# Pre-norm attention with a routed layer on one core: steps of the attention loop placed anew, x loaded straight to its lasting place, first statistics in groups

## The chip, the core and the metric

The kernel runs on one NeuronCore of a Trainium2 chip. Its engines are PE (TensorE, matmuls; PEld is its weight load), DVE (VectorE), ACT (ScalarE), POOL (GpSimd) and SP (SyncE, which here only issues DMAs). They run their own instruction streams and meet at semaphores. The metric is the device time of one execution in microseconds; lower is better.

## The reference

x has 32 batches of 256 rows of 128 numbers, float32. The layer norms have no weights.

```python
x = x + attn(_layernorm(x), wq, wk, wv, wo, bo)        # 16 heads of depth 8, softmax over 256 keys
x = x + ffn(_layernorm(x), router_w, w_fc, w_proj, shared_fc, shared_proj)

# ffn, on flat = x of 8192 rows
logits = flat @ router_w.T                              # 8 experts
topk_p, topk_i = jax.lax.top_k(softmax(logits), 2)
combine[arange(T)[:, None], topk_i] += topk_p / topk_p.sum(-1, keepdims=True)
for e in range(E):
    out = out + _mlp(flat, w_fc[e], w_proj[e]) * combine[:, e:e + 1]   # relu, square, d_ff 512
out = out + _mlp(flat, shared_fc, shared_proj)
```

## The kernel before

Each engine's program is written by hand, and so is its order. The attention is a software pipeline over steps t from -3 to 33, each engine looping over t and, inside a step, over 16 slots h, one for each head. In step t, PE makes for batch t+2 the transpose of the normalised x (`xnT_use`, L617) and the q and k projections (`project_qk`, L624 and L625); for batch t+1 the v projection (L632); for batch t the scores of head h (L643), of which DVE takes the row maxima (`row_max`, L1050); for batch t-1 the transpose of the maxima (`maxT`, L653, "mT"); for batch t-2 the transposed scores (L666), of which ACT takes the exponentials (L877), and the products with v (`pv`, L677, four groups n of four heads in two key halves k); for batch t-3 the turning of the attention output (`oT`, L689), its transpose (`concT_use`, L705) and the output projection (`project_o`, L712, "wo"); for batch t-4 the transpose of the second normalised x (`xn2T_use`, L697) and the router (`route`, L723).

The small matrices all share one PSUM bank, `ps_shared`, used in the fixed order xnT, v, mT, xn2T, concT, wo; each use ends with a copy by ACT (or the residual by DVE, L1085), which counts `shared_free` up. Scores have three banks, transposed scores two. Products, turned outputs and q and k share other banks.

q and k are split into three bfloat16 parts, since the scores are sums over six products of parts: ACT takes the high part (`q_hi`, L863), DVE subtracts it (`qk_left`, L1045, in slot 13), ACT takes the middle part (`qk_mid`, L916), POOL the low one (`qk_lo`, L563). SP stores the parts to DRAM in six transfers (L431, L434), and in the next step, once they have landed, loads them back in another layout in four (L413), for the scores of the step after. Two small transfers (L422) put the maxima beside q.

x comes batch by batch, 128 KB each, into a ring of eight places (`x_in`, L383). DVE takes its statistics (`stats_in`, L1024, slot 10, and `mean_variance`, L1038, slot 11, for batch t+3), POOL normalises it (L527 to L533) and adds bo to x in place (L556). The residual (L1085) adds the attention and writes `x1_all`, which lasts to the end. Second statistics (L1031) and the second normalising follow, and POOL scatters the rows to slots in DRAM (L544, four indirect DMAs per batch).

Routing is done for groups of four batches, in 30 small DVE instructions (links) whose places `LINK_SLOT` sets: in a cycle of four steps, twelve lie in the first, seventeen in the second, one at the start of the third. The steps with t = 8, 12, ... begin such a cycle. PE counts in the second (L732 to L737).

After the loop come the shared and the routed perceptron on PE, in tiles of 512 rows, and the sums.

## Time and profile before

| | us |
|---|---|
| median of 3 runs | 965.12 (964.37 to 965.25) |
| the profiled execution | 964.48 |
| its span, first to last instruction | 962.8 |
| PE busy, at a mean granted clock of 0.946 | 882.2 |
| DVE busy | 740.9 |
| ACT busy | 579.8 |
| POOL busy | 510.1 |

Busy times are those of recorded instructions; matmuls are pipelined and their ends modelled, so PE's busy time is not work at its peak. The granted clock is the share of full speed that the chip grants TensorE: 1.00 is 2.4 GHz and 0.50 is 1.2 GHz. Where two instructions of an engine follow at once, a row's duration overlaps the next start a little; the time that an instruction takes of a full engine is read from start to start.

### The profile page before, as it was taken

What the parts mean: (1) busy time and instruction counts of PE and PEld (TensorE: products, weight loads), DVE (VectorE), ACT (ScalarE), POOL (GpSimd) and SP (SyncE); (2) the same over time, 40 slices, a digit from 0 to 9 for tenths busy, and PEclk for the clock granted to TensorE, in tenths of its full rate; (3) what the DMA queues carried; (4) which work ended last, traced back from release to release, by engine and by line L of the source; (5) the groups of instructions that cost most, each with busy time, mean ns of one, the idle gap of its engine ahead of it and who ended that gap; (6) DMA issues with size and microseconds to landing.
All of it is one profiled execution on the core that took longest, in us unless ns stands there. A gap on an engine that the chain in (4) does not pass through costs nothing.

```text
span 962.8 us, 22324 instructions
## 1 busy us (share of the span) xinstructions
PE 882.2 (92%) x7696; PEld 571.1 (59%) x7696; DVE 740.9 (77%) x1786; ACT 579.8 (60%) x1164; POOL 510.1 (53%) x657
## 2 busy tenths in 40 slices
PE   2789999999898999999989988999999999999995
PEld 1334444444443444444434347799999999999985
DVE  2779989899998898989998437777777777777673
ACT  2157877687776777867777643345555454545541
POOL 5132433466665665656653426505555555555497
PEclk9569999899999999999999769899999999999998
DMA  5646354545454545453542002525555554554286
GB/s 124 140 91 146 98 121 106 125 117 137 120 133 118 136 121 133 116 138 101 147 109 63 26 12 75 172 66 166 156 156 169 146 173 147 166 150 143 65 276 218
DMA packets 108692, 123.28 MB, mean 128 GB/s; under 512 B 13798, under 2 KB 81510, under 8 KB 108582
## 3 DMA queue, kind: packets, MB, share of 16 engines
q1 hardware_dynamic: 99494, 102.70, 40.6%
q0 software_dynamic: 9088, 19.15, 6.4%
q8 instruction: 64, 1.05, 0.5%
q14 instruction: 46, 0.38, 0.1%
HBM read 69.91 MB, written 51.00 MB: 126 GB/s over the span
## 4 chain that ended last, share of the span: by engine, by line
PE 70%; DVE 12%; issue 5%; POOL 5%; ACT 4%; DMA 2%; SPq 1%; POOLq 0%; DVEq 0%
PE ps_o L677 13%; PE ps_s L643 11%; PE ps_s L801 10%; DVE neg_max L1050 6%; PE ps_st L817 6%; PE ps_o L817 5%; PE ps_turn L817 5%; PE ps_st L801 3%; PE ps_turn L689 2%; PE ps_shared L632 2%; POOL row_place L598 2%; PE ps_shared L712 2%; DVE qk_place L1045 2%; PE ps_shared L783 2%; PE ps_o L723 2%
## 5 line engine op out<-in xcount | busy, mean ns | idle before, releaser
L1050 DVE TENSOR_REDUCE neg_max<-ps_s 128x2 f32<-128x512 f32 x512 | 342.1, 684 | 62.6 <-PE ps_s L643 57.3
L877 ACT ACTIVATE prob_place<-ps_st 128x512 f32<-128x512 f32 x512 | 293.4, 600 | 68.7 <-PE ps_st L666 64.8
L643 PE MATMUL ps_s<-k_place,place 48*128 48x256 bf16 x1024 | 192.0, 286 | 36.7 <-DVE neg_max L1050 20.4
L589 POOL DMA_INDIRECT pair_rows<-x_place,mark_row x156 | 149.7, 960 | 140.9 <-DVE mark_row L1237 76.9
L666 PE MATMUL ps_st<-place,k_place 51*128 51x256 bf16 x1024 | 190.6, 283 | 2.4 <-ACT prob_place L877 2.4
L677 PE MATMUL ps_o<-prob_place,v_aug 128*32 128x256 f32 x2048 | 174.0, 414 | 0.7 <-ACT prob_place L877 0.7
L945 ACT ACTIVATE k_place<-prob_place 128x512 f32<-128x512 f32 x148 | 93.2, 631 | 124.4 <-DVE prob_place L1220 116.1
L643 PEld LDWEIGHTS ps_s<-k_place,place 48*128 48x128 bf16 x1024 | 63.9, 96 | 154.0 <-DVE neg_max L1050 96.0
L544 POOL DMA_INDIRECT slot_rows<-row_place,choice_row x128 | 126.0, 984 | 38.6 <-issue 31.8
L1220 DVE TENSOR_SCALAR prob_place<-ps_s 128x512 f32<-128x512 f32 x165 | 113.5, 691 | 10.2 <-PE ps_s L801 5.4
L527 POOL TENSOR_TENSOR rstd<-mv,eps_sb 128x2 f32<-128x2 f32 x64 | 12.7, 198 | 199.3 <-DVE mv L1038 196.1
L801 PE MATMUL ps_s<-xT_parts,fc_parts 128*128 128x512 f32 x351 | 90.2, 401 | 0.0
L945 ACT ACTIVATE prob_place<-prob_place 128x512 f32<-128x512 f32 x72 | 45.4, 631 | 58.5 <-DVE prob_place L1220 54.1
L677 PEld LDWEIGHTS ps_o<-prob_place,v_aug 128*32 128x32 f32 x2048 | 41.5, 111 | 59.1 <-issue 37.0
L666 PEld LDWEIGHTS ps_st<-place,k_place 51*128 51x128 bf16 x1024 | 62.0, 95 | 14.1 <-ACT prob_place L877 9.9
L801 PEld LDWEIGHTS ps_s<-xT_parts,fc_parts 128*128 128x128 f32 x351 | 63.1, 189 | 11.6
L563 POOL TENSOR_TENSOR qk_place<-qk_place 128x512 bf16<-128x512 f32 x32 | 37.0, 1156 | 56.6 <-ACT qk_place L916 56.6
L1210 DVE TENSOR_TENSOR fc_parts<-place,fc_parts 128x512 fp32r<-128x512 f32 x39 | 27.0, 692 | 44.5 <-ACT fc_parts L936 44.5
L817 PE MATMUL ps_o<-place,prob_place 128*128 128x128 f32 x416 | 48.6, 275 | 0.0
L817 PE MATMUL ps_turn<-place,k_place 128*128 128x128 f32 x416 | 48.6, 275 | 0.0
L817 PE MATMUL ps_st<-place,k_place 128*128 128x128 f32 x416 | 48.6, 275 | 0.0
L817 PEld LDWEIGHTS ps_turn<-place,k_place 128*128 128x128 f32 x416 | 47.5, 192 | 0.1
(163 smaller groups left out, 1451.1 us busy)
## 6 DMA issues: line engine op xcount, KB each, us to landing
k_parts<-qk_place SPq DMA_DIRECT2D x96, 128.0 KB
place<-q_parts SPq DMA_DIRECT2D x64, 192.0 KB, 3.8
k_place<-k_parts SPq DMA_DIRECT2D x64, 192.0 KB, 4.3
place<-slot_rows SPq DMA_DIRECT2D x39, 272.0 KB, 3.3
place<-in_w_fc SPq DMA_DIRECT2D x39, 256.0 KB, 3.1
place<-in_w_proj SPq DMA_DIRECT2D x39, 256.0 KB, 2.7
row_place<-pair_rows SPq DMA_DIRECT2D x32, 256.0 KB, 3.4
q_parts<-qk_place SPq DMA_DIRECT2D x32, 192.0 KB
```

The lines of the kernel that those rows point to most:

```text
L544: pool.indirect_dma_start(out=slot_rows, out_offset=bass.IndirectOffsetOnAxis(choice_row[:, b // U % 2, r, at:at + 1], 0), in_=rows[:, b % ...
L563: pool.tensor_tensor(qk_parts[:, b % 2, 2, :, :], qk_rest[:, :, :], qk_parts[:, b % 2, 1, :, :], ALU.subtract).then_inc(qk_lo_ready, 1)
L589: pool.indirect_dma_start(out=pair_rows, out_offset=bass.IndirectOffsetOnAxis(mark_row[:, j % V, q:q + 1], 0), in_=y[:, j % V, q, :], in_o ...
L643: done = pe.matmul(ps_s[S_BANK[h]][:, q, :], q_stack[part, b % U, h // 2, q * P:(q + 1) * P], k_stack[part, b % U, h // 2, :], start=True, ...
L666: done = pe.matmul(ps_st[h % 2][:, k, :], k_stack[part, b % U, g // 2, k * P:(k + 1) * P], q_stack[part, b % U, g // 2, :], start=True, st ...
L677: last = pe.matmul(ps_o[32 * j:32 * j + 32, 0:S], v_aug[:, b % U, k, 4 * g + j, second:second + 2, :].rearrange("p a c -> p (a c)"), probs ...
L801: last = pe.matmul(ps_h[f][:, :], weights, xT_parts[:, b % V, a, :], start=n == 0, stop=n == len(PRODUCTS) - 1)
L817: last = pe.matmul(ps_y[b % V][:, q, :], hid[b % V][:, f, q * P:(q + 1) * P], proj_sb[:, f, :] if j is None else proj[:, j % V, f, :], sta ...
L877: act.activation(probs[:, other(h) % 8, :, :], ps_st[h % 2][:, :, :], ACT.Exp, scale=SCALE).then_inc(exp_done, 1)
L945: act.activation(hid[b % V][:, f, :], relu[:, f % 2, :], ACT.Square).then_inc(hid_done, 1)
L1050: dve.tensor_reduce(neg_max[:, b % 2, :, h], ps_s[S_BANK[h]][:, :, :], AX.X, ALU.max, negate=True).then_inc(max_done, 1)
L1220: dve.tensor_scalar(relu[:, f % 2, :], ps_h[f][:, :], 0.0, None, ALU.max).then_inc(relu_done, 1)
```

## The change

PE's order inside a slot is turned round: the scores come first, the products with v behind them, then the small pieces, whose slots a table gives. q and k are projected in different slots.

```diff
+    AT = {"xnT": 0, "v": 3, "oT": 4, "mT": 5, "xn2T": 7, "concT": 9, "route": 10, "count": 10, "wo": 12, "q": 12, "k": 14}
+    PV_AT = [(5, 7), (9, 10), (13, 15), (1, 2)]
```

Before, the slots were xnT 0, v 3, oT 4, mT 5, xn2T 7, concT 8, wo 10, route and count 10, q and k 12, and pv (5, 6), (9, 10), (13, 14), (1, 2). ACT's copies follow an exponential instead of going ahead of it; q_hi stands in slot 14 and qk_mid in slot 1 of the next step. On DVE the row maximum comes first in its slot, qk_left stands in slot 0 of the next step, split_max in slots 1 to 4, the residual in 12, second statistics in 13 and 14.

x is loaded in eleven groups straight into `x1_all`, and its statistics are taken by groups. An entry of the table is the step of its statistics, the first batch and the one behind the last:

```diff
+    X_GROUPS = [(-3, 0, 1), (-3, 1, 2), (-2, 2, 6), (-1, 6, 18), (0, 18, 20), (1, 20, 22),
+                (2, 22, 24), (3, 24, 26), (4, 26, 28), (5, 28, 30), (6, 30, B)]
...
-        y = x_place[:, 0:V * Q * D].rearrange("p (n q d) -> p n q d", n=V, q=Q)
+        y = sb("y", [P, V, Q, D])
...
+            def load_group(n):
+                _, first, last = X_GROUPS[n]
+                sp.dma_start(x1_all[:, first:last, :, :], x_batches(first, last)).then_inc(x_loaded[n], 16)
...
+            load_group(2)
             sp.wait_ge(consts_ready, 4)
...
-                if t + 4 >= 2:
-                    load_x(t + 4)
+                for n in range(3, len(X_GROUPS)):
+                    if X_GROUPS[n][0] == t + 1:
+                        load_group(n)
```

On POOL the reciprocal root is taken by groups, and the order of a step is another:

```diff
+            def rstd_in(n):
+                _, first, last = X_GROUPS[n]
+                wait(pool, mv1_ready, last)
+                pool.tensor_tensor(rstd1[:, first:last, :], mv1[:, first:last, :, 1], eps_sb[:, 0:last - first, :],
+                                   ALU.add).then_inc(eps1_added, 1)
+                wait(pool, eps1_added, n + 1)
+                pool.tensor_tensor(rstd1[:, first:last, :], rstd1[:, first:last, :], minus_half[:, 0:last - first, :],
+                                   ALU.pow).then_inc(rstd1_ready, 1)
...
             for t in range(FIRST, DRAIN):
+                for n in range(len(X_GROUPS)):
+                    if X_GROUPS[n][1] == t + 3:
+                        rstd_in(n)
+                normalise_in(t + 3)
+                normalise_out(t - 3)
+                qk_lo(t + 2)
                 scatter(t - 10)
-                normalise_in(t + 3)
-                qk_lo(t + 2)
-                normalise_out(t - 3)
```

On DVE the statistics of a group stand one batch to a slot:

```diff
+            def group_stats(n, part):
+                _, first, last = X_GROUPS[n]
+                for b in range(first, last):
+                    if (b - first) % H == part:
+                        stats_in(b)
+                    if b > first and (b - first) % H == part:
+                        mean_variance_in(b - 1)
+                    if b == last - 1 and (b - first) % H == part:
+                        mean_variance_in(b)
```

On DVE, at the end of step 14 and the start of step 15 (L1045 is qk_left, L1050 the row maximum, L1031 and L1038 statistics, L1059 the first piece of split_max), before:

```order
L1050 TENSOR_REDUCE neg_max<-ps_s 128x2 [waits scores_done]
L1031 BN_STATS stats<-x_all 128x6 [waits mv2_ready,shared_free]
L1031 BN_STATS stats<-x_all 128x6
L1050 TENSOR_REDUCE neg_max<-ps_s 128x2 [waits scores_done]
L1045 TENSOR_TENSOR qk_place<-ps_turn,qk_place 128x512 [waits qk_lo_ready,qk_hi_ready]
L1050 TENSOR_REDUCE neg_max<-ps_s 128x2 [waits scores_done] x3
L1038 BN_AGGR mv<-stats 128x2 [waits xn2_ready,stats2_done]
L1038 BN_AGGR mv<-stats 128x2
L1059 CAST m_parts<-neg_max 128x2x2x8 [waits mT_done,max_done]
L1050 TENSOR_REDUCE neg_max<-ps_s 128x2 [waits scores_done]
```

and now, at the same place (L1089 is qk_left, L1094 the row maximum, L1075 and L1082 statistics, L1103 split_max):

```order
L1094 TENSOR_REDUCE neg_max<-ps_s 128x2 [waits scores_done]
L1075 BN_STATS stats<-x_all 128x6 [waits mv2_ready,shared_free]
L1075 BN_STATS stats<-x_all 128x6
L1094 TENSOR_REDUCE neg_max<-ps_s 128x2 [waits scores_done]
L1082 BN_AGGR mv<-stats 128x2 [waits xn2_ready,stats2_done]
L1082 BN_AGGR mv<-stats 128x2
L1094 TENSOR_REDUCE neg_max<-ps_s 128x2 [waits scores_done] x2
L1089 TENSOR_TENSOR qk_place<-ps_turn,qk_place 128x512 [waits qk_lo_ready,qk_hi_ready]
L1094 TENSOR_REDUCE neg_max<-ps_s 128x2 [waits scores_done]
L1103 CAST m_parts<-neg_max 128x2x2x8 [waits mT_done,max_done]
```

qk_left has moved behind the row maximum of head 0 of the next step, and the aggregate of the second statistics ahead of the step's end.

On PE, from xn2T (L697) to the scores of head 9 of a step, before:

```order
L697 MATMUL ps_shared<-ident,row_place 128x128
L643 MATMUL ps_s<-k_place,place 128x256 [waits exp_done,max_done]
L666 MATMUL ps_st<-place,k_place 128x256
L643 MATMUL ps_s<-k_place,place 128x256
L666 MATMUL ps_st<-place,k_place 128x256
L705 MATMUL ps_shared<-ident,conc 128x128 [waits conc_ready,shared_free]
L705 MATMUL ps_shared<-ident,conc 128x128
L643 MATMUL ps_s<-k_place,place 128x256 [waits exp_done,max_done]
```

and now, where L722 is xn2T, L668 and L691 are the scores, L702 the products with v and L730 concT:

```order
L722 MATMUL ps_shared<-ident,row_place 128x128
L668 MATMUL ps_s<-k_place,place 128x256 [waits exp_done,max_done]
L691 MATMUL ps_st<-place,k_place 128x256
L668 MATMUL ps_s<-k_place,place 128x256
L691 MATMUL ps_st<-place,k_place 128x256
L668 MATMUL ps_s<-k_place,place 128x256 [waits exp_done,max_done]
L691 MATMUL ps_st<-place,k_place 128x256
L668 MATMUL ps_s<-k_place,place 128x256
L691 MATMUL ps_st<-place,k_place 128x256
L702 MATMUL ps_o<-prob_place,v_aug 32x256 [waits exp_done]
L702 MATMUL ps_o<-prob_place,v_aug 32x256 x3
L730 MATMUL ps_shared<-ident,conc 128x128 [waits conc_ready,shared_free]
```

concT now has the scores of two heads and a group of products between itself and xn2T, where it had the scores of one head.

## Rows read from the trace of the kernel before

**Rows 1.** The page, first part: engine, busy us, share of the span, instructions.

```profile
PE 882.2 (92%) x7696; PEld 571.1 (59%) x7696; DVE 740.9 (77%) x1786; ACT 579.8 (60%) x1164; POOL 510.1 (53%) x657
```

**Rows 2.** Stretches, qk_left to qk_left: bounds, length, busy by engine, clock, DMA, GB/s.

```profile
175.51:194.10 18.59, 17.01 (x156) 7.68 (x152) 14.27 (x36) 11.91 (x26) 9.68 (x14) 0.82 0.45 110
...
225.05:241.43 16.38, 14.97 (x176) 7.14 (x172) 15.54 (x50) 12.36 (x28) 9.86 (x14) 1.00 0.51 124
...
322.21:337.44 15.23, 14.54 (x160) 6.74 (x156) 13.60 (x33) 12.04 (x27) 9.81 (x15) 1.00 0.50 133
337.44:353.16 15.72, 14.87 (x164) 6.88 (x160) 15.02 (x43) 12.55 (x29) 10.14 (x15) 1.00 0.53 130
353.16:371.01 17.85, 16.42 (x176) 7.49 (x172) 15.63 (x50) 12.35 (x28) 9.85 (x14) 0.90 0.48 115
371.01:387.00 15.99, 14.21 (x156) 6.59 (x152) 14.02 (x37) 11.73 (x26) 9.55 (x14) 1.00 0.51 127
```

**Rows 3.** PE's timeline in step 15: start, duration, line, idle before it and releaser.

```profile
261.17 0.64 PE L677 MATMUL ps_o<-prob_place,v_aug 128*32 128x256 f32 x8
261.74 0.71 PE L632 MATMUL ps_shared<-wv_sb,qk_place 128*128 128x128 f32 x4
262.39 0.28 PE L643 MATMUL ps_s<-k_place,place 48*128 48x256 bf16 x1
...
263.20 0.66 PE L689 MATMUL ps_turn<-ident,o_sb 128*128 128x128 f32 x4 [0.20 <-ACT o_sb L884]
...
266.60 0.44 PE L705 MATMUL ps_shared<-ident,conc 128*128 128x128 f32 x2
...
272.95 0.27 PE L643 MATMUL ps_s<-k_place,place 48*128 48x256 bf16 x1 [0.15 <-ACT prob_place L877]
...
274.31 0.44 PE L617 MATMUL ps_shared<-ident,qk_place 128*128 128x128 f32 x2
274.68 0.28 PE L643 MATMUL ps_s<-k_place,place 48*128 48x256 bf16 x1
```

**Rows 4.** DVE's timeline in the same step.

```profile
259.96 0.59 DVE L1059 CAST m_parts<-neg_max 128x32 bf16<-128x32 f32 x1
...
261.81 0.17 DVE L1065 CAST m_parts<-m_rest 128x32 bf16<-128x32 f32 x1
...
268.60 0.47 DVE L1024 BATCH_NORM_STATS2 stats<-x_place 128x6 f32<-128x128 f32 x2
...
269.83 0.24 DVE L1038 BATCH_NORM_AGGREGATE mv<-stats 128x2 f32<-128x6 f32 x2
```

**Rows 5.** qk_lo on POOL, SP's store and load issues (timeline), and the loads' landing (L413).

```profile
259.36 1.16 POOL L563 TENSOR_TENSOR qk_place<-qk_place 128x512 bf16<-128x512 f32 x1 [1.61 <-ACT qk_place L916]
...
262.02 1.51 SPq L434 DMA_DIRECT2D k_parts<-qk_place  x3
265.05 0.33 SPq L413 DMA_DIRECT2D place<-q_parts  x1
...
266.35 0.42 SPq L413 DMA_DIRECT2D k_place<-k_parts  x1
...
DMA to landing us min/median/max: 2.9/4.2/5.7
```

**Rows 6.** Half-microsecond stretches with PE's busy time and the granted clock.

```profile
290.50:291.00 0.50, 0.29 (x4) 1.00 0.00 0
...
291.50:292.00 0.50, 0.50 (x8) 0.50 0.10 32
```

**Rows 7.** DMA in the ramp (length, clock, DMA share, GB/s), and the first scores' wait.

```profile
8.00:9.00 1.00, 1.00 1.09 256
...
11.00:12.00 1.00, 1.00 0.88 318
...
27.22 0.55 PEld L643 LDWEIGHTS ps_s<-k_place,place 48*128 48x128 bf16 x6 [8.94 <-DMA k_place<-k_parts]
```

More of the change, by code:

```diff
@@ L45, in build, with x_group @@
     U = 4
-    XR = 8
     RR = 12
     FIRST, DRAIN = -3, B + 2
+    X_GROUPS = [(-3, 0, 1), (-3, 1, 2), (-2, 2, 6), (-1, 6, 18), (0, 18, 20), (1, 20, 22),
+                (2, 22, 24), (3, 24, 26), (4, 26, 28), (5, 28, 30), (6, 30, B)]
+    WIDEST = max(last - first for _, first, last in X_GROUPS)
+    def x_group(b):
+        return [first <= b < last for _, first, last in X_GROUPS].index(True)
     GQ = U * QB
@@ L333, in build, with x_batches @@
         x_rows = x.rearrange("b s d -> (b s) d")
-        def x_batch(b):
-            return x_rows[b * S:(b + 1) * S, :].rearrange("(p q) d -> p q d", p=P)
+        def x_batches(first, last):
+            return x_rows[first * S:last * S, :].rearrange("(b p q) d -> p b q d", p=P, q=QB)
         def chunk_rows(t, c):
@@ L1251, in step @@
             def step(t):
[L1252 removed]
+                on = {d: 0 <= t + d < B for d in (1, 0, -1, -3)}
                 if t == 1:
@@ L1258, in step @@
                 for h in range(H):
+                    if on[0]:
+                        row_max(t, h)
                     for g, n in links_at(t, h):
                         link(g, n)
-                    if h < 4 and on[-1]:
-                        split_max(t, h)
+                    if h == 0 and on[1]:
+                        qk_left(t - 1)
+                    if 1 <= h < 5 and on[-1]:
+                        split_max(t, h - 1)
                     if h == 5 and on[-3]:
```

202 lines of the change are left out of this document (100 added, 102 removed).

## The prediction, made before the changed kernel was run

> **What bounds the kernel now.** I read the page's busy shares first [rows 1], then a table of stretches, one attention step each, cut at the qk_left subtraction of DVE (L1045) [rows 2], then one such step instruction by instruction on PE and DVE [rows 3, 4], then the way of q and k through DRAM [rows 5].
>
> The attention loop runs to about 560 us and the routed layer takes the rest; the change leaves the layer's code alone, so the time hangs on the loop. The step table shows four kinds of step, in a cycle that the routing links make: 15.23 us without links (call it D), 15.72 with twelve links on DVE (A), 16.38 or 17.86 with seventeen (B), 15.98 behind it (C) [rows 2]. In D PE is recorded busy 14.54 of 15.23 and DVE 13.60. So neither engine is full, and the reader is to see why the step is still longer than either.
>
> PE's own work in a step I add up from start to start: a group of eight PV instructions takes 0.57 (261.17 to 261.74), v 0.65 (261.74 to 262.39) [rows 3]. Read the same way in that timeline, scores with the transposed scores of a head take 0.33, or 0.22 where the next head follows at once; oT 0.5, mT 0.2, the three pairs of transposes 0.37 each, wo 0.64, the router 0.54, q and k 0.53 each. Twelve heads at 0.33, four at 0.22, eight PV at 0.57, and 4.75 for the rest: about 14.1. The other 1.1 us are gaps: 0.2 in front of oT, which waits for the copy of o (263.20), 0.2 in front of concT, which waits for the xn2T copy that ACT has only just got (266.60), 0.2 in front of head 14, whose bank waits for an exponential that queues behind q_hi (272.95) [rows 3], and some 0.5 in front of heads 1, 10 and 15.
>
> B adds DVE work: 15.63 busy [rows 2]. In three of six B steps, and in one more (175.51 to 194.10, clock 0.82), the granted clock also falls. In the half-microsecond table it is full at 290.50 and 0.50 at 291.50 [rows 6], the lower level, after a stretch in which PE waited several times for DVE's row maxima. That is the difference between 16.38 and 17.86, 1.5 us each, and 2.6 in the long one.
>
> **The change, part by part.**
>
> *PE's order.* The same instructions in other slots. concT stands two heads behind xn2T instead of one, oT a head behind the copy of o, q and k are parted (12, 14), and the small pieces follow a head's scores, so ACT and DVE have their input before PE turns to them. Three heads instead of four follow each other at once, so PE's work becomes 14.2. Walking a D step with these pieces, 0.545 us per exponential and 0.05 for a semaphore, every exponential that PE needs ends 0.1 to 0.5 ahead of its use, at heads 4, 5 and 1 just so. I get 14.3, and take 14.5 for what the walk misses. The bounds are 14.2 (no gap left) and 15.2 (all gaps come back elsewhere). Gain in D: 0.7 us.
>
> *First statistics.* stats_in and its aggregate cost DVE 0.47 and 0.24 in each step [rows 4]. They go to steps -3 to 6, two batches per step from 0 on, and from step 7 on DVE has 0.7 less at most: 12.9 in D, 14.3 in A, 14.9 in B [rows 2]. In D and A this is under PE's 14.2 to 14.5 and worth nothing by itself; in B it is worth nearly its full size. A becomes 14.75 (gain 0.95). B is then 14.2 of PE plus 0.45 for the counting matmuls, against 14.9 of DVE, whose work lies densest around slots 12 to 15; I take 15.5 against 16.37 (0.85), between 14.9 and 16.4.
>
> *qk_left.* It moves from slot 13 to behind head 0 of the next step, ahead of qk_mid on ACT (head 1), qk_lo on POOL (now behind normalise_out), six stores, four loads, and the scores of the step after. Before: qk_lo starts 259.36 and takes 1.16, the last store is issued by 263.53, the loads leave from 265.05 to 266.77, land a median 4.2 later (2.9 to 5.7) and so by 270.6, and head 0 of the next step is at 274.3 to 274.7 [rows 3, 5]: 4 us to spare. After, counted from the start S of head 0: row maximum done at 1.05, qk_left 1.65, qk_mid 2.6, qk_lo 3.8, loads landed 10.1 later, at 13.9, and the two mT transfers behind them near 14.1. The step is 14.5. The reserve shrinks from 4 us to about 0.5. In C, DVE comes in late from B, qk_left ends 1.1 later, and the scores of the next step wait: C about 15.1 (gain 0.85), bounds 14.5 and 16.3.
>
> *x.* From step 6 on its 128 KB load is gone from the steps, which leaves DMA engines freer behind the k loads; cover for the rest is complete, since POOL works 9.8 of 15.2 [rows 2]. bo_sb and the residual only change their place. Scatter goes behind qk_lo: its four instructions then run beside the stores instead of the loads, priced at nothing to 0.5 on the way of q and k.
>
> *Ramp.* 512 KB and 1.5 MB of x join an interval in which the DMA engines are already full (8 to 12 us, 256 and 318 GB/s) [rows 7]. At 250 GB/s the 1.5 MB last 6 us, to about 18.4, and the first stores of q and k, issued at 15.87, end perhaps 1 us late; but the stores of batch 1 no longer stand between those of batch 0 and its loads. Head 0 at 27.22 [rows 7] stays within 1 us. Batch 1's qk_left now waits for that head, so steps 0 and 1, 12.8 and 13.2 long, become about 14: together +2 us, bounds -1 and +5.
>
> *Clock.* Without the bunched waits at the start of B, I expect most of the falls to go: of 3 x 1.5 + 2.6 = 7.1 us I count 5, bounds 0 and 7. The Trainium skill says, in "TensorE: Matmul & The Clock Gate", section "A second HAM failure mode: psum-queue depth-cycling", that short idle times between groups of matmuls can make the clock go back and forth. The fall at 291 agrees [rows 6].
>
> *A rule against the change.* The cast of split_max took 0.59 at 259.96, while POOL worked on qk_lo, and 0.17 at 261.81 [rows 4, 5]. After the change qk_lo and normalise_out run beside both casts, up to 0.8 on DVE per step, which only B would feel: 6 x 0.8 = 5 us at most, inside the bounds of B. The Trainium skill, "GPSIMD Engine Reference", section "Key points", says that GpSimd shares its SBUF interfaces with VectorE and that they contend where VectorE works in a two-port mode or with two SBUF inputs.
>
> **Sum.** Steps 3 to 7, with larger x loads in the way: 5 x 0.4 = 2.0. D, 5.5 of them: 3.9. A, 6: 5.7. B, 6: 5.1. C, 6: 5.1. Clock: 5. Ramp: -2. Together 24.8 us. The profiled execution took 964.48 us (its span 962.8 and 1.7 around it) and gives 939.7; the median of the runs is 0.64 higher, so 940.3; I say 940.
>
> **Rivals.**
> 1. *The way of q and k binds.* If it takes 15.2 from S instead of 14.1 (a landing of 5.7 instead of 4.2 does nearly that), D stays 15.2, A 15.3, B 15.7, C 16.2: 5 us in six cycles, 5 of clock, -3 in the ramp: 958. For it: the reserve of half a microsecond. Against it: the x load behind it goes.
> 2. *The same, and slower.* It decides from the point at which the way exceeds the mean step of 16: that needs 2 us more than I reckon, for instance store and load held up by the scatters, whose transfers now meet the stores. At 16.0 and 17.2 in C, the six cycles lose 12, the early steps 4, the ramp 3, the clock gives 7: 977.
> 3. *The gaps move, or the clock still falls,* now at the passage from B to C where DVE is latest. Six falls at 1.5 cost 9 and the 5 are not won: 940 + 14 = 954.
> 4. *The change works better than the walk:* D and the early steps at PE's 14.2 (10.5 x 1.0), A and C at 14.5 (7 and 9), B at 15.0 (8), no falls (7), no loss in the ramp: 42 us, 923.
> That the statistics are not moved or x not loaded early can be excluded from the order of instructions.
>
> **How the numbers follow.** Forecast 0.52 (930 to 949), rival 1 0.18, rival 2 0.09, rival 3 0.14, rival 4 0.07. A range of 927 to 961 holds the forecast, rivals 1 and 3 nearly whole and a part of 4. A measurement of this kernel can tell 0.2%, 2 us, from no change. Faster: the forecast, rivals 3 and 4 and nine tenths of 1, 0.87; same 0.04; slower 0.09.
>
> **What would show it.** In the table of steps: D 14.5, B 15.5, C longer than D. On PE: the waits in front of oT and concT gone, and head 0's wait, where there is one, for DMA k_place or the mT transfer; if it stands in every step and over 1 us, rival 1 is right. Clock 1.00 in the B steps. BN_STATS only of x_all's second use from step 7 on. The prediction is wrong if D stays above 15, if the routed layer's 400 us change by more than 2, or if head 0 of batch 0 starts after 30 us.

## The result, and the profile after

| | before | after |
|---|---|---|
| median | 964.36 (957.56 to 966.50, 19 runs) | 974.13 (965.67 to 983.88, 19 runs) |
| ratio, 95% interval | | 1.009 (1.0066 to 1.0113) |
| the profiled execution | 964.48 | 969.51 |
| its span | 962.8 | 967.7 |

The change makes the kernel slower by 0.9%, 9.8 us in the medians. Here and below the medians are of all executions, the ratios of those that were not in a slow state (15 of 19 of the changed kernel, with a median of 972.5). The profiled execution is one of the quicker of the changed kernel, 4.6 us under its median, so what follows explains 5 of the 9.8 directly; the rest is spread between executions.

The page of the changed kernel, first part, as [rows 1]:

```profile
PE 879.1 (91%) x7696; PEld 564.3 (58%) x7696; DVE 742.1 (77%) x1786; ACT 586.1 (61%) x1164; POOL 501.4 (52%) x615
```

The work is the same, but for POOL, which has 42 instructions less through the groups of x. The fourth part of the page, the chain of work that ended last, is where the two differ:

```profile
PE 52%; DMA 11%; issue 10%; POOL 9%; DVE 9%; SPq 7%; ACT 1%; POOLq 0%; DVEq 0%; ACTq 0%
```

Before, that row read:

```profile
PE 70%; DVE 12%; issue 5%; POOL 5%; ACT 4%; DMA 2%; SPq 1%; POOLq 0%; DVEq 0%
```

PE's share is eighteen points lower; DMA's is 9 higher, SP's issuing 6 and POOL's 4. These are the links of one chain: POOL's qk_lo, SP's stores and loads, their landing.

Now the table of stretches of the changed kernel, qk_left to qk_left (L1089), with the columns of [rows 2]:

```profile
271.15:286.71 15.56, 14.43 (x162) 6.67 (x164) 13.27 (x31) 12.35 (x28) 10.83 (x15) 1.00 0.46 123
...
303.30:324.25 20.95, 20.84 (x184) 8.48 (x180) 15.36 (x47) 13.54 (x29) 9.64 (x13) 0.70 0.38 92
...
371.45:388.10 16.65, 16.53 (x184) 7.17 (x180) 14.68 (x47) 13.37 (x29) 9.63 (x13) 0.92 0.46 115
388.10:404.26 16.16, 13.90 (x153) 6.42 (x150) 13.05 (x31) 11.59 (x26) 9.71 (x14) 1.00 0.47 117
404.26:421.48 17.22, 17.22 (x162) 7.54 (x164) 13.76 (x31) 12.67 (x28) 9.73 (x14) 0.80 0.47 111
```

The four kinds of step are gone. With links or without, 23 of the 24 steps between 94 and 486 us take 15.3 to 17.3 us, and the clock is below 1.00 in eleven of the 24. A period that doesn't care what is computed in it is that of a loop through something else. The table of waits, from 100 to 480 us (engine, tile, line, what it waited for; us in total, times, longest), says which:

```profile
PEld ps_s L668 <- DMA k_place<-k_parts: 27.6, 16, 2.7
...
PE ps_s L668 <- DMA place<-mT: 16.3, 10, 2.2
```

The two rows on DMA have no counterpart before. In one step, PE's timeline about head 0 at 370.30:

```profile
368.22 0.64 PE L702 MATMUL ps_o<-prob_place,v_aug 128*32 128x256 f32 x8
370.30 0.27 PE L668 MATMUL ps_s<-k_place,place 48*128 48x256 bf16 x1 [1.43 <-DMA place<-mT]
...
371.78 1.08 PE L702 MATMUL ps_o<-prob_place,v_aug 128*32 128x256 f32 x8
```

PE has finished slot 15 at 368.8, stands still for 1.4 us, and behind the wait the same eight products take 1.08 instead of 0.64: the clock has fallen. In half-microsecond stretches (columns as in [rows 6]):

```profile
369.00:369.50 0.50, 0.00 (x0) 0.00 (x0) 0.45 (x2) 0.09 (x1) 0.50 (x2) 1.00 0.02 4
369.50:370.00 0.50, 0.00 (x0) 0.00 (x0) 0.00 (x0) 0.00 (x0) 0.50 (x2) 1.00 0.00 0
...
370.50:371.00 0.50, 0.50 (x6) 0.29 (x2) 0.29 (x1) 0.26 (x1) 0.46 (x1) 0.66 0.00 0
371.00:371.50 0.50, 0.50 (x6) 0.13 (x4) 0.50 (x3) 0.49 (x2) 0.00 (x0) 0.50 0.00 0
```

So this wait is paid twice, once as idle time and once in 3 us at 1.2 GHz. Not every wait is: behind those of 1.7, 1.6 and 1.5 us that end at 125.87, 221.63 and 436.15 the clock stays at 1.00. Note the last two columns too: from 369.0 on the DMA engines move next to nothing (share 0.02, 4 GB/s, then nothing; in stretches of 0.1 us the last traffic ends at 369.2), and head 0 still doesn't start for 1.1 us.

What came before is read on SP's queue, in the step of that wait:

```profile
358.28 1.45 SPq L441 DMA_DIRECT2D q_parts<-qk_place  x3
359.77 1.53 SPq L444 DMA_DIRECT2D k_parts<-qk_place  x3
363.13 0.33 SPq L422 DMA_DIRECT2D place<-q_parts  x1
...
364.43 0.42 SPq L422 DMA_DIRECT2D k_place<-k_parts  x1
364.90 1.48 SPq L432 DMA_DIRECT2D place<-mT  x2
```

Head 0 of that step was at 354.51 (call it S). qk_lo ends at 358.25, the stores are issued by 361.30, the loads may go at 363.13, the second mT transfer starts at 365.64, and 4.7 us later PE goes on. 15.8 us have passed, and PE's own work was done in 14.3.

**Where the time went over the kernel.** The transpose xn2T (L697 before, L722 after) happens once in a step, so it serves as a milestone. In PE's timeline it stands in step 4 at 90.8 before and at 100.8 after; in step 30 and behind the last step before at

```profile
509.64 0.44 PE L697 MATMUL ps_shared<-ident,row_place 128*128 128x128 f32 x2
...
568.48 0.48 PE L697 MATMUL ps_shared<-ident,row_place 128*128 128x128 f32 x1
```

and after at

```profile
526.55 0.33 PE L722 MATMUL ps_shared<-ident,row_place 128*128 128x128 f32 x1
...
573.33 0.41 PE L722 MATMUL ps_shared<-ident,row_place 128*128 128x128 f32 x2
```

The ramp and the steps to 4 lose 9.9 us, the next 26 steps 7.0 (16.11 and 16.38 each in the mean), and the last four win back 12.1. This last part is a matter of the clock. Before, the steps that drain the pipeline ran at half of it (PEclk 0.50 from about 544 to the end of the loop):

```profile
530.00:545.00 15.00, 13.63 (x132) 5.37 (x132) 8.12 (x34) 11.45 (x26) 9.07 (x13) 0.96 0.07 22
545.00:560.00 15.00, 14.47 (x83) 5.07 (x83) 2.13 (x10) 7.87 (x15) 2.90 (x4) 0.50 0.06 20
```

and after at the whole:

```profile
535.00:550.00 15.00, 14.23 (x169) 6.15 (x170) 12.83 (x33) 12.35 (x25) 6.38 (x10) 1.00 0.07 22
550.00:565.00 15.00, 14.88 (x148) 6.09 (x145) 6.86 (x30) 13.19 (x30) 9.32 (x12) 1.00 0.10 31
```

From the first shared perceptron tile (L801 at 569.8, L829 at 574.2) to the end of the span it is 393.0 and 393.5 us: the routed layer is the same.

### The profile page after: what moved, and what is told of

Its sections match the earlier page's. It is cut to its first block, busy times and chain, and to the rows that moved or that the text cites. A ratio compares the mean times of both kernels' runs of the same rounds, so it can differ in the third digit from the quotient of the medians.

```text
span 967.7 us, 22240 instructions
## 1 busy us (share of the span) xinstructions
PE 879.1 (91%) x7696; PEld 564.3 (58%) x7696; DVE 742.1 (77%) x1786; ACT 586.1 (61%) x1164; POOL 501.4 (52%) x615
## 3 DMA queue, kind: packets, MB, share of 16 engines
q8 instruction: 64, 1.05, 0.5%
## 4 chain that ended last, share of the span: by engine, by line
PE 52%; DMA 11%; issue 10%; POOL 9%; DVE 9%; SPq 7%; ACT 1%; POOLq 0%; DVEq 0%; ACTq 0%
PE ps_s L829 10%; PE ps_o L702 7%; PE ps_s L668 6%; PE ps_st L845 6%; PE ps_o L845 5%; DMA place<-mT 5%; PE ps_turn L845 5%; DVE neg_max L1094 4%; DMA k_parts<-qk_place 3%; PE ps_st L829 3%; SPq L422 2%; POOL row_place L619 2%; SPq L441 2%; POOL qk_place L575 2%; PE ps_st L691 2%
## 5 line engine op out<-in xcount | busy, mean ns | idle before, releaser
L1094 DVE TENSOR_REDUCE neg_max<-ps_s 128x2 f32<-128x512 f32 x512 | 343.0, 682 | 79.8 <-PE ps_s L668 76.0
L668 PE MATMUL ps_s<-k_place,place 48*128 48x256 bf16 x1024 | 195.5, 291 | 51.2 <-DMA place<-mT 26.5
L610 POOL DMA_INDIRECT pair_rows<-y,mark_row x156 | 149.7, 960 | 141.3 <-DVE mark_row L1281 77.2
L691 PE MATMUL ps_st<-place,k_place 51*128 51x256 bf16 x1024 | 189.4, 284 | 0.3 <-ACT prob_place L905 0.2
L702 PE MATMUL ps_o<-prob_place,v_aug 128*32 128x256 f32 x2048 | 172.6, 411 | 0.4 <-ACT prob_place L905 0.4
L668 PEld LDWEIGHTS ps_s<-k_place,place 48*128 48x128 bf16 x1024 | 64.9, 96 | 172.6 <-issue 65.4
L584 POOL TENSOR_TENSOR rstd<-mv,eps_sb 128x2 f32<-128x2 f32 x32 | 6.2, 195 | 166.6 <-DVE mv L1082 166.6
L829 PE MATMUL ps_s<-xT_parts,fc_parts 128*128 128x512 f32 x351 | 90.8, 403 | 0.0
L973 ACT ACTIVATE prob_place<-prob_place 128x512 f32<-128x512 f32 x72 | 45.4, 631 | 58.8 <-DVE prob_place L1264 54.4
L702 PEld LDWEIGHTS ps_o<-prob_place,v_aug 128*32 128x32 f32 x2048 | 41.2, 110 | 58.8 <-issue 33.1
L829 PEld LDWEIGHTS ps_s<-xT_parts,fc_parts 128*128 128x128 f32 x351 | 63.1, 189 | 12.1
L691 PEld LDWEIGHTS ps_st<-place,k_place 51*128 51x128 bf16 x1024 | 62.7, 96 | 8.6 <-ACT prob_place L905 3.3
```

What stands on the lines that cost most here:

```text
L610: pool.indirect_dma_start(out=pair_rows, out_offset=bass.IndirectOffsetOnAxis(mark_row[:, j % V, q:q + 1], 0), in_=y[:, j % V, q, :], in_o ...
L668: done = pe.matmul(ps_s[S_BANK[h]][:, q, :], q_stack[part, b % U, h // 2, q * P:(q + 1) * P], k_stack[part, b % U, h // 2, :], start=True, ...
L691: done = pe.matmul(ps_st[h % 2][:, k, :], k_stack[part, b % U, g // 2, k * P:(k + 1) * P], q_stack[part, b % U, g // 2, :], start=True, st ...
L702: last = pe.matmul(ps_o[32 * j:32 * j + 32, 0:S], v_aug[:, b % U, k, 4 * g + j, second:second + 2, :].rearrange("p a c -> p (a c)"), probs ...
L829: last = pe.matmul(ps_h[f][:, :], weights, xT_parts[:, b % V, a, :], start=n == 0, stop=n == len(PRODUCTS) - 1)
L973: act.activation(hid[b % V][:, f, :], relu[:, f % 2, :], ACT.Square).then_inc(hid_done, 1)
```

## The experiments

The theory: the way of q and k through DRAM, which the change starts later, now sets the period of the loop. The first rivals are x (its large loads and moved statistics) and the places on PE and ACT. Each ratio is to the kernel before, run on the same chip.

**e1: the kernel before, with only the way made late.** k in slot 14, q_hi in 14, qk_left and qk_mid in the next step.

```diff
-                    if h == 14 and on[2]:
-                        qk_mid(t)
+                    if h == 1 and on[1]:
+                        qk_mid(t - 1)
...
-                    if h == 13 and on[2]:
-                        qk_left(t)
+                    if h == 0 and on[1]:
+                        qk_left(t - 1)
```

> The kernel before, with only the way of q and k moved late: k projected in slot 14, q_hi in slot 14, qk_left behind head 0 of the next step, qk_mid in slot 1. Everything else, x too, as before. Theory (the way of q and k through DRAM binds when it starts that late): head 0 waits for the loads or for mT in most steps, as in the changed kernel, and the time rises to 970 to 990 us from about 964. Rival (the harm is in the large x loads or in the other places): within 3 us of the kernel before.

Measured: 974.43 (963.91 to 980.24), 1.0075 (1.0028 to 1.0122). The same two waits appear, 22.1 us for k and 17.4 for mT in the stretch from 100 to 480. The late way alone brings a loss of the size of the change's, with nothing else of the change.

**e2 and e11: the changed kernel, with only the way made early again.**

```diff
-    AT = {..., "q": 12, "k": 14}
+    AT = {..., "q": 12, "k": 12}
...
-                normalise_out(t - 3)
                 qk_lo(t + 2)
+                normalise_out(t - 3)
...
-                    if h == 1 and on[1]:
-                        qk_mid(t - 1)
+                    if h == 14 and on[2]:
+                        qk_mid(t)
...
-                    if h == 0 and on[1]:
-                        qk_left(t - 1)
+                    if h == 13 and on[2]:
+                        qk_left(t)
```

> The changed kernel, with only the way of q and k moved back: q and k in slot 12, q_hi in 12, qk_left in 13, qk_mid in 14, and qk_lo ahead of normalise_out on POOL. Theory (the late way hides a gain that the other places do bring): the DMA waits of head 0 vanish, steps without links take 14.3 to 14.7 us, and the time is 938 to 952 us. Rival (the places bring nothing, or the x part costs): 962 us or more.

Measured: 944.20 (937.55 to 945.50), 0.9787 (0.9715 to 0.9859). The kinds of step are back:

```profile
316.17:330.88 14.71, 14.16 (x160) 6.61 (x156) 12.94 (x29) 12.36 (x27) 10.25 (x14) 1.00 0.50 128
...
345.73:366.24 20.51, 18.84 (x176) 8.18 (x172) 15.83 (x47) 12.69 (x28) 10.29 (x14) 0.75 0.37 94
```

14.71 without links, 14.85 with twelve, no wait for a DMA at head 0. What is left is the step with seventeen links, where PE waits for DVE and the clock may fall: 16.3 us at a clock of 1.00, 17.8 to 20.6 where it fell. The wait ahead of it is the same: PE waits 1.6 us for a row maximum in six such steps, and the clock stays up in three of them and falls in three.

> e2 once more (the changed kernel with q and k in slot 12, q_hi 12, qk_left 13, qk_mid 14, qk_lo ahead of normalise_out), for a narrower interval. Theory: 938 to 947, ratio to the kernel before 0.975 to 0.985. Rival (e2 was a lucky set of few executions with no fall of the clock): above 950.

Measured: 939.73 (936.01 to 947.12), 0.9793 (0.9736 to 0.9850). The first measurement holds.

**e3: the changed kernel, with k neither stored nor loaded from batch 4 on.** The scores then use a k that is stale, so this leaves out a part of the computation.

```diff
-                        for stack, kept in ((q_stack, q_dram), (k_stack, k_dram)):
+                        for stack, kept in ((q_stack, q_dram), (k_stack, k_dram))[:2 if b < U else 1]:
...
-                    for first, every, last in ((0, 3, 1), (1, 3, 1), (2, 3, 2)):
+                    for first, every, last in ((0, 3, 1), (1, 3, 1), (2, 3, 2))[:3 if b < U else 0]:
```

> The changed kernel, in which k is neither stored to DRAM nor loaded from it from batch 4 on (those scores are taken with the k of earlier batches), so that the way of q and k has half the transfers; every engine instruction on PE, ACT, DVE and POOL stays. Theory: the way ends 3 us or more earlier, no step waits for it, 935 to 952 us. Rival (DVE or the late qk_left itself, not the transfers, holds PE): 965 us or more.

Measured: 926.92 (926.55 to 928.20), 0.9635 (0.9574 to 0.9696). Its steps are what the change's own places give once the way is shorter:

```profile
315.44:329.80 14.36, 14.36 (x162) 6.63 (x164) 13.25 (x31) 12.33 (x28) 10.36 (x16) 1.00 0.27 78
...
344.22:360.18 15.96, 15.03 (x180) 6.92 (x172) 14.93 (x46) 12.66 (x29) 10.40 (x15) 1.00 0.24 70
```

The first has no links, the last has seventeen; with twelve it is 14.42. In the first PE is busy from end to end. So the new order on PE does what it was reckoned to do, and the way, with the falls of the clock that come with it, takes 44 us (by the ratios) to 47 (974.1 less 926.9) from it. The time is 8 us under the 935 to 952 that the theory gave it.

**e4: the kernel before, with only x's part** (groups, places, statistics).

> The kernel before, with only the x part of the change: groups loaded straight into x1_all, their statistics and reciprocal roots by groups; all places and POOL's order as before. Theory (x is not what costs): 958 to 965 us, the second steps of the link cycle up to 0.7 us shorter. Rival (the 1.5 MB load in the ramp delays the first stores): the first scores over 2 us later and 967 us or more.

Measured: 962.99 (955.34 to 969.06), 1.0004 (0.9962 to 1.0046). x costs and brings nothing by itself; steps without links stay at 15.24. Those with links are 0.3 shorter (15.37 and 16.10 instead of 15.72 and 16.38), the one behind them 0.3 longer, and the ramp is 2.9 longer.

**e5: the changed kernel, with the way later still**, qk_mid in slot 3.

```diff
-                    if h == 1 and on[1]:
+                    if h == 3 and on[1]:
                         qk_mid(t - 1)
```

> The changed kernel with one line changed: qk_mid on ACT in slot 3 of the next step instead of slot 1, so that the way of q and k starts about 2.4 us later and nothing else moves. Theory (the way binds in nearly every step): each of some 31 steps grows by 1.9 to 2.5 us, 1030 to 1050 us in all. Rival (it binds in few steps, or other waits take turns with it): under 1000 us.

Measured: 1037.64 (1032.46 to 1039.91), 1.0793 (1.0705 to 1.0882).

```profile
PEld ps_s L668 <- DMA k_place<-k_parts: 47.0, 17, 4.9
PE ps_s L668 <- DMA place<-mT: 25.6, 10, 4.4
```

Two slots are 1.8 us of PE's work (two heads, two groups of products); in the traces the second mT transfer starts 14.35 us behind head 0 in the mean, where it started 12.03 behind it in the changed kernel, and the steps are 2.35 longer (18.73 instead of 16.38). 63.5 us were lost in the medians, 68.6 between the profiled executions. Every delay of the way goes into the period at its full size.

**e6: the kernel before, with all places of the change and x as it was.**

> The kernel before with only the places of the change; x stays in its ring, with one load of 128 KB a step behind the loads of q and k. Theory: the way of q and k binds as in the changed kernel, and the x load stands in it ahead of the mT transfers: 972 to 988 us, not faster than the changed kernel. Rival (the large x loads or the grouped statistics are what made the changed kernel slow): under 965 us.

Measured: 973.97 (969.14 to 983.56), 1.0158 (1.0056 to 1.0261). With e4 this settles that the places are the cause and not x; e1 and e2 settle which of them, those of the way.

**e7 and e8: earlier than e2.** q in slot 8, k and q_hi in 11, qk_left in 12, qk_mid in 13; e8 has mT in slot 6 as well.

```diff
-    AT = {..., "q": 12, "k": 14}
+    AT = {..., "q": 8, "k": 11}
...
+                    if h == 13 and on[2]:
+                        qk_mid(t)
...
+                    if h == 12 and on[2]:
+                        qk_left(t)
```

> A version meant to be fast: the changed kernel with q projected in slot 8, k and q_hi in 11, qk_left in 12, qk_mid in 13, qk_lo ahead of normalise_out. Theory: with the way out of the question, the rest is PE's own work of 14.2 in a step without links, and the pieces of PE lie more evenly than in the version with q and k in 12: 926 to 940 us. Rival (the version with q and k in 12 is already at its bound): 942 to 946 us.

> The same with mT in slot 6 instead of 5, so that PE does not reach it ahead of split_max on DVE. If that wait costs in the steps with many links (0.3 to 0.9 us a step where it stands), 2 to 6 us less than with mT in slot 5; if PE is held by DVE's row maxima there anyway, the same time.

Measured: 974.59 (966.50 to 975.47), 1.0120 (1.0032 to 1.0208), and 969.93 (961.06 to 974.80), 1.0071 (1.0025 to 1.0117). I expected a gain and got a loss, though no wait for a DMA stands in these steps. The intervals of the two overlap, so a gain from mT in slot 6 is not shown. In e7 DVE's timeline shows one reason:

```profile
273.98 0.69 DVE L1094 TENSOR_REDUCE neg_max<-ps_s 128x2 f32<-128x512 f32 x1 [0.26 <-PE ps_s L668]
274.59 0.68 DVE L1089 TENSOR_TENSOR qk_place<-ps_turn,qk_place 128x512 f32<-128x512 f32 x1
275.18 0.41 DVE L1129 TENSOR_TENSOR x_all<-ps_shared,x_all 128x256 f32<-128x256 f32 x1
275.51 0.68 DVE L1094 TENSOR_REDUCE neg_max<-ps_s 128x2 f32<-128x512 f32 x1
```

qk_left and the residual (L1129) now stand one behind the other, 0.9 us between two row maxima, and PE waits 0.45 us for the next one. The steps of e7 are 15.28 and 15.40, with seventeen links 17.25 to 17.47, behind those 16.60, and four with a lower clock took 18.5 to 25.6. In the first kind the wait is not the larger part of the loss: e2's has a wait of 0.49 of its own, and PE is recorded busy 14.77 us where it was 14.16. There these places cost PE itself 0.6 us: q, k and wo, which now stand apart, take 1.9 us together from start to start instead of 1.5, and the scores of two pairs of heads follow each other at once instead of three. Behind the steps with seventeen links, 1.7 us longer than in e2, waits of 0.8 and 1.4 for row maxima stand, where e2 has one of 0.9. How much of e7's time each place costs was not tried.

**e9 and e10: two places between e2 and the change.** e9: k and q_hi in 13, qk_left 14, qk_mid 15, qk_lo ahead of normalise_out. e10: the change, with qk_left in slot 15 and qk_mid in slot 0.

> The changed kernel with k in slot 13, q_hi in 13, qk_left in 14, qk_mid in 15 and qk_lo ahead of normalise_out: the way of q and k starts about 0.9 us later than in e2 (q and k in 12, qk_left 13, qk_mid 14) and about 2.5 us earlier than in the changed kernel. Theory (the way binds only from the point at which it is longer than PE's own step): e2 had no wait for a DMA at head 0, so 0.9 us less reserve changes nothing in D, and the time is that of e2, 938 to 947; no waits for DMA k_place in the table of waits. Rival (the time follows the way's start everywhere, slot by slot): 33 steps x up to 0.9 us later, 955 to 970.

> The changed kernel with qk_left one slot earlier (15, behind the row maximum of head 15) and qk_mid one slot earlier (0 of the next step); q, k, q_hi and POOL's order as in the change. Theory: the way ends 0.9 to 1.1 us earlier than in the changed kernel, whose steps were 16.1 in the mean against 14.7 to 14.9 of PE with the way out of the way; most steps fall to 15.0 to 15.3, so 33 x 0.9 = 30 us at most and, with waits that remain behind the longer steps, 945 to 960. Rival (the places of PE and ACT cost the time, not the start of qk_left): 970 to 978 as the changed kernel.

Measured: e9 932.21 (929.09 to 934.77), 0.9694 (0.9642 to 0.9746); e10 958.29 (947.45 to 970.17), 0.9919 (0.9876 to 0.9962). e9 is faster than both kernels, and than the 938 to 947 that the theory gave it. Its steps are no shorter than e2's,

```profile
314.14:328.96 14.82, 14.26 (x160) 6.62 (x156) 13.00 (x29) 12.36 (x27) 10.29 (x14) 1.00 0.50 128
...
343.92:359.85 15.93, 14.73 (x174) 7.03 (x172) 14.90 (x46) 12.58 (x29) 10.26 (x14) 1.00 0.50 120
```

but in the profiled execution the clock falls in none of them, where those of e2 and e11 show three and two such steps (17.7 to 20.6 us). Of the 7 us between the profiled executions of e11 and e9, 3.4 stand in the 26 steps; most of the rest stands behind the loop. e10 fits the theory in its time: one slot of delay taken away, 16 us less. Its trace, of an execution of 968.8 us, doesn't show that gain: the first load leaves only 0.3 us earlier than in the changed kernel in the mean, and the steps take 16.3 in the mean, as there.

**e12: e2 without k's transfers**, with e3's edit (so again a part left out).

> e2 with k neither stored nor loaded from batch 4 on (part of the scores' operands is then stale, so the output isn't the reference's): 3 of 6 stores and 2 of 4 loads less in each step. e3 did this in the changed kernel and had D steps of 14.15, e2 has 14.71. If the 0.56 us come from the places (q and k side by side in 12 instead of parted), this kernel keeps D at 14.6 to 14.8 and takes 936 to 944. If they come from the transfers (waits of PE's row maxima or copies on a memory that the transfers use), D falls to 14.2 and the time to 922 to 930.

Measured: 948.28 (943.45 to 953.29), 0.9839 (0.9767 to 0.9912). The steps are as the first reading had it: 14.71 to 14.72 without links, as in e2. The time missed its 936 to 944, for five steps in which the clock fell (19.2 to 21.9 us). So the difference in the steps of e2 and e3 is the price of places, not of traffic, and half of the traffic has no price where the way has a reserve. (The 14.15 that the expectation gives for e3 is its step behind the seventeen links; without links it is 14.36, and the difference 0.35, not 0.56.)

**e13 and e14: only the tail of the way, in SP's queue.** Which term had been mis-sized was still open. e13 is the changed kernel, with the mT transfers issued in SP's wait for the stores instead of behind the loads. e14 also issues both k loads ahead of both q loads.

```diff
             def step(t):
+                b = t - 1
+                if 0 <= b < B:
+                    wait(sp, shared_free, shared_after(t, "mT"))
+                    for a in range(2):
+                        sp.dma_start(q_stack[...], mT[...]).then_inc(m_stacked[b % 2], 16)
                 b = t + 1
...
-                    for a in range(2):
-                        for stack, kept in ((q_stack, q_dram), (k_stack, k_dram)):
+                    for stack, kept in ((k_stack, k_dram), (q_stack, q_dram)):
+                        for a in range(2):
```

> The changed kernel with SP's two mT transfers issued ahead of the four loads (mT is copied at 329.1 in the step whose stores are issued by 329.87 and whose loads leave at 331.72, so they fit in SP's wait). Theory (the tail of the way, the mT transfers behind the loads, is a part of what binds): head 0 then waits for the second k load alone, issued 1.3 behind the first load and landing some 5.3 later, S + 8.9 + 1.3 + 5.3 = 15.5 instead of 15.9 to 16.0, about 0.4 us per step: 955 to 968, and no wait for DMA place<-mT. Rival (the mT transfers are late only by chance and the head of the way decides alone): 970 to 978.

> As e13, and the two k loads ahead of the two q loads. Theory: the last k load lands at S + 8.9 + 0.4 + 5.3 = 14.6, the last q load at S + 8.9 + 1.3 + 3.8 to 5.0 = 14.0 to 15.2, so the step falls to about 15.1: 33 x 0.9 = 30 us less than the changed kernel, 938 to 955. Rival (whatever is issued last lands last, since the transfers share the engines): no more than e13, 955 to 968.

Measured: e13 961.37 (951.96 to 973.29), 0.9954 (0.9908 to 0.9999); e14 945.27 (941.94 to 953.01), 0.9827 (0.9763 to 0.9890). Both lie in the theory's ranges. In e13 the wait for mT is gone and that for k stands in 21 steps; in e14 head 0 waits for the last q load. SP's timeline of e14:

```profile
331.59 1.52 SPq L444 DMA_DIRECT2D k_parts<-qk_place  x3
333.15 1.48 SPq L420 DMA_DIRECT2D place<-mT  x2
336.68 0.80 SPq L428 DMA_DIRECT2D k_place<-k_parts  x2
337.52 0.89 SPq L428 DMA_DIRECT2D place<-q_parts  x2
```

Six issues in another order are worth 25 us by the ratios and 29 by the medians (974.1 to 945.3), with no instruction moved on any compute engine. Of that e13's part, the two mT transfers, is 13. For the k loads ahead of the q loads the reason that I gave doesn't hold. It is now the q loads that land late, a median 4.4 us behind their issue against 3.3 for k, where the changed kernel has 3.8 and 4.3: what is issued last lands last, as the rival said. In the steps that wait for a load, head 0 starts 5.2 us behind the first load instead of 6.5 in e13, but that load leaves 1.2 later in the mean, behind k's stores. In the traced executions (953.0 us for e14, 961.8 for e13) the 26 steps take 412.1 us in e14 against 413.1, and 5 of the 9 us between the two stand ahead of them. So what this second turn brings inside the loop is not shown.

**e15 and e16.** e15 is e9 with e14's order, as a control. e16 is e10 with e14's order and qk_lo ahead of normalise_out.

> e9 (q 12, k and q_hi 13, qk_left 14, qk_mid 15, qk_lo ahead of normalise_out) with SP's order of e14. Theory: in e9 no wait for these transfers stands in the steps, so an earlier landing is worth nothing: 928 to 936, D 14.82. Rival (the order of SP's transfers helps by itself, for instance by less contention): under 925.

> e10 (q 12, k and q_hi 14 as in the change, qk_left 15, qk_mid 0) with SP's order of e14 and qk_lo ahead of normalise_out. Theory: the way becomes S + 8.5 + 0.4 + 5.3 = 14.2 for k and 13.6 to 14.8 for q, and PE's own step with these places is the 14.15 to 14.42 that e3 showed: D 14.2 to 14.8, A and C to 15, B 15.5 to 16, 922 to 938. Rival (the reserve is too small and the clock falls behind short waits): D over 15 and 945 to 958, as e10.

Measured: e15 931.03 (929.03 to 931.85), 0.9685 (0.9625 to 0.9745): e9's time within the measurement, as it must be where the way doesn't bind. e16 931.09 (926.01 to 937.94), 0.9705 (0.9655 to 0.9756), with the shortest steps of any version that leaves nothing out:

```profile
296.65:310.63 13.98, 13.80 (x154) 6.34 (x154) 13.07 (x32) 11.68 (x26) 9.02 (x12) 1.00 0.48 135
310.63:324.86 14.23, 14.16 (x156) 6.40 (x152) 13.04 (x29) 12.20 (x27) 10.32 (x14) 1.00 0.51 133
```

but those with twelve links take 15.0 to 16.0, where e3's take 14.42, and the q load is waited for again (18 waits, 14.0 us from 100 to 480). e9, e15 and e16 can't be told apart in their medians, and all three are 3% under the kernel before.

## Why the prediction was wrong, point by point

Forecast 940 in 927 to 961, with 0.87 for faster; measured 974.1. The outcome is rival 2 (977, chance 0.09): the way of q and k as the bound, at a period of 16. That its figure is so near is in part luck. It had the six cycles lose 12 us, the early steps and the ramp 7, and the clock give 7 back; in the profiled execution the 26 steps lose 7.0, what is ahead of them 9.9, and the drain, which it didn't name, gives 12.1.

**The step that failed** is the one on qk_left, "loads landed 10.1 later, at 13.9, and the two mT transfers behind them near 14.1. The step is 14.5. The reserve shrinks from 4 us to about 0.5." From POOL's and SP's timelines, medians over 23 steps of the changed kernel between 100 and 500 us, counted from head 0:

| | reckoned | measured |
|---|---|---|
| qk_lo ends | 3.8 | 3.74 |
| first load issued | 8.3 | 8.94 (8.12 to 10.59) |
| second mT transfer starts | not reckoned | 11.9 |
| head 0 of the step after | 14.1 to be free | 16.0 |

The head of the way was right to 0.1. Of the 1.9 that were missing, 0.6 stand between qk_lo and the first load. I had read that stretch off one step, 4.5 us, nearly the shortest there is; its median was 4.9 before and is 5.1 now, as the loads leave 1.9 behind the last store's issue instead of 1.5, and in both kernels SP at times needs up to 3 us instead of 1.5 for three stores. The other 1.3 are the tail, the term that was mis-sized most: reckoned 5.8 from the first load to the last landing, measured 7.1. I let everything land a median 4.2 behind its issue and put the mT transfers 0.2 behind the loads. But four loads and two mT transfers are issued one after the other, and the last to land counts, not the median one. The chain of waits of the changed kernel names that last one in thirteen of its steps between 100 and 500 us, ten times mT and three times k (start, time to landing):

```profile
232.31 4.40 DMA k_place<-k_parts
249.78 4.25 DMA place<-mT
...
333.02 5.66 DMA k_place<-k_parts
...
365.68 4.37 DMA place<-mT
```

The ten rows on mT have a median of 3.8 (2.6 to 4.7), and PE goes on 0.25 behind the landing: 11.9 + 3.8 + 0.25 = 16.0, the step that was measured. That mT comes last could be read before the change. There too SP issues mT last, behind the x load:

```profile
332.45 0.37 SPq L383 DMA_DIRECT2D x_place<-in_x  x1
332.87 1.48 SPq L422 DMA_DIRECT2D place<-mT  x2
```

The second mT transfer starts at 333.6. If it takes the 4.05 of above until PE can go on (an estimate, as no wait shows its landing here), it is there at 337.6, and head 0 needs it at 339.48:

```profile
339.48 0.28 PE L643 MATMUL ps_s<-k_place,place 48*128 48x256 bf16 x1
```

The reserve of the kernel before was some 1.8 us in this step, not 4. The medians of its 22 steps say the same: qk_lo ends 1.05 behind head 0 and the way ends at 13.4. The change puts it 2.7 later, and 13.4 + 2.7 is 16.1. With that reserve the sum would have had D, A and C at 16, above the 15.23 to 15.98 of before [rows 2]. SP's 3 us for three stores are no new thing either (2.94 at 342.06 before), so the scatters that rival 2 named as a cause are not shown to be one. e13 is the proof that the tail counted, e5 that a delay counts in full. The Trainium skill, "DMA: Bandwidth & Descriptors", section "Anatomy of one DMA — SWDGE (gpsimd) path", says of a DMA that GpSimd issues that most of its fixed cost of about 2 us is the confirmation that the last byte has been written. These transfers are SP's; the 1.1 us without traffic ahead of head 0 at 370.30 are of that kind, and no run here shows what they consist of.

**PE's order: right.** Own work 14.2, a walk of 14.3, 14.5 taken. With a shorter way D is 14.36 in e3 and 14.23 in e16, between the forecast's 14.5 and rival 4's 14.2.

**A, B and C without the way:** in e3 A is 14.42 (reckoned 14.75), B 15.5 to 16.0 (15.5), C 14.15 (15.1, since I had the way delay it). B is in the upper half of its bounds.

**x: right in its sum**, worth nothing by itself in e4, but the 0.7 us that I gave the steps with seventeen links came as 0.28 there and were lost again in the step behind. The ramp was mis-sized: head 0 of batch 0 starts at 28.55 instead of 27.22 [rows 7], a little over the 1 us allowed, but steps 0 to 4 already run at the way's period, 14.9 and 16.0 for the first two where I had 14, and lose 9.9 instead of 2. With x's part alone (e4) the same milestone is 2.9 late, and in e9 2.7, near the 2 reckoned for the ramp; so the other 7 us go with the late way. The first statistics of two batches a step cost more than I had: in e3 the steps up to 139 us take 15.3 to 15.5, with PE waiting 0.5 us for a row maximum and 0.6 for a piece of m_parts, and the next one without links takes 14.35.

**Clock: half right, for a reason I had not counted.** I reckoned with 7.1 us of falls in the loop and missed the larger one: the drain of the kernel before ran some 25 us at 0.50, and this is gone in the changed kernel and in e9 (from step 30 to behind the last: 58.8 us before, 46.8 after, 45.5 in e9). PE's timeline of before shows what stood ahead of it:

```profile
542.28 0.39 PE L666 MATMUL ps_st<-place,k_place 51*128 51x256 bf16 x2 [0.71 <-ACT prob_place L877]
542.60 0.64 PE L677 MATMUL ps_o<-prob_place,v_aug 128*32 128x256 f32 x8
...
545.53 0.60 PE L666 MATMUL ps_st<-place,k_place 51*128 51x256 bf16 x2 [0.61 <-ACT prob_place L877]
546.07 1.08 PE L677 MATMUL ps_o<-prob_place,v_aug 128*32 128x256 f32 x8
```

These are short waits for exponentials, now that PE has no scores to fill them with; in the changed kernel none over 0.5 us is left there. With x's part alone (e4) the drain still runs at 0.50, with the late way alone (e1) it falls to 0.50 near its end, and in none of the traces with the new places is its last part below 1.00; so the places on PE and ACT took the fall away. That these waits caused it is not shown: e1 has the same one of 0.71, and the clock stays at 1.00 until behind a later one of 0.84. In the loop, the falls did not go but came in other places, behind head 0's waits. The rule that I cited there, in the Trainium skill, "TensorE: Matmul & The Clock Gate", section "A second HAM failure mode: psum-queue depth-cycling", agrees with both in that short idle times stood ahead of the falls shown; e2, with the clock up in three steps and down in three behind the same 1.6 us, shows that such a wait alone doesn't decide it.

**The rule against the change**, which the prediction took from the Trainium skill, "GPSIMD Engine Reference", section "Key points", cost little. The first cast (L1103) took a median of 0.17, where it had 0.33 before, and once 1.04; the subtraction behind it (L1106) had a median of 0.48, where it had 0.21 before, and reached 0.75. The two together are 0.1 us longer than before.

**The range.** The working said that the reserve was half a microsecond, with landings that vary by 2.8, and still gave rival 2 only 0.09 and left it outside. A term that is subtracted from 14.1 to leave 0.5, and whose parts are known to 1 or 2 us, is a coin toss, and the range should have held 977. The chance for faster is also 0.89 and not 0.87 by its own terms.

What stays open: why the clock falls in the profiled executions of e2 and e12 and in no step of e9's, whose longest wait for a row maximum is 1.1 us against 1.6 in e2. Open is also what the k loads ahead of the q loads bring (e14). Nor was it tried whether a version with e16's short steps and e9's reserve would be faster than both.

## What to carry to other kernels

A round trip through DRAM that a pipeline hides is a loop of its own: before work at its head is moved, add the whole way up from first instruction to last landing, with every transfer that SP issues in that stretch, and compare its end with the need of its reader; the busy shares and the waits show nothing of it while a reserve is left, and everything as soon as it is gone. Of several transfers in a row, reckon with the last one's landing. And where such a way binds, look at the order in the queue first: small transfers whose data is ready belong in the queue's own waits (e13). Of loads of the same size, the ones issued last landed last here, whichever they were (e14).

## What the hardware showed beyond what I expected

- A wait of PE can cost more than its length: behind the one of 1.4 us at 370.30 the granted clock was 0.50 from about 370.8 to 374, which at half speed is another 1.6 us. It need not: the clock stayed at 1.00 behind waits of 1.5 to 1.7 in the same trace, and behind three of six like waits of 1.6 in e2.
- The clock can stay down for long: 25 us at 0.50 in the drain of before, with PE recorded busy 14.47 us of the 15.00 from 545 to 560.
- Transfers complete well behind their last traffic: it ended at 369.2, and the reader started at 370.3.
- Of four loads of the same size in a row, those issued later land later behind their own issue too: in the order q, k, q, k the k loads took a median 4.3 us (3.7 to 5.9) and the q loads 3.8 (3.0 to 5.0), in the order k, k, q, q of e14 the q loads 4.4 (3.4 to 5.1) and the k loads 3.3 (2.8 to 4.3). Halving the traffic (e12) changed no step at a clock of 1.00.
- The time is uneven from one execution to the next: 18 us between the lowest and the highest of 19 runs of the changed kernel, 15 in those of the kernel before over all sessions (951.7 to 967.1), 14 in ten of e8, which waits for no DMA, and 6 in six of e9. So that unevenness is no mark of the round trip alone.
